# First layer's matmuls: exact fp32 on k 0 and 1 of all weight blocks, fp32 routing and low-rank second factor, other loads in 3 KB rows

**Profiler page.** One profiled execution on the slowest core, in us unless ns is written; L12 is line 12 of the kernel. 1 busy time (PEld: TensorE's weight loads), 2 busy tenths in 40 slices (PEclk: granted clock), 3 DMA queues, 4 the chain that ended last, 5 costly groups with the idle time before them and its releaser, 6 DMA issues.

```text
span 195.2 us, 3670 instructions; the slowest of 8 cores (192.5 to 195.2 us)
## 1 busy us (share of the span) xinstructions
PE 185.3 (95%) x1599; PEld 165.0 (85%) x1599; DVE 72.9 (37%) x171; ACT 41.4 (21%) x78; POOL 2.6 (1%) x19
## 2 busy tenths in 40 slices
PE   7299998998999999999999999999999999999993
PEld 2179998996888888888888888888888888888882
DVE  0149397976312313123132231584735200111101
ACT  3147182108101011010010100554422000000000
POOL 0010000000000000000000000000000000000000
PEclk9759999999999999999999999999999999999999
DMA  4999999910789989999998542000000000000000
GB/s 60 230 292 258 297 307 346 314 60 0 194 266 293 249 289 288 276 288 281 257 304 271 199 122 97 0 0 3 0 0 3 27 27 30 27 27 3 29 27 27
DMA packets 10239, 29.62 MB, mean 152 GB/s; under 512 B 1392, under 2 KB 2928, under 8 KB 10224
## 3 DMA queue, kind: packets, MB, share of 16 engines
q1 hardware_dynamic: 10224, 29.40, 50.2%
HBM read 28.34 MB, written 1.05 MB: 151 GB/s over the span
## 4 chain that ended last, share of the span: by engine, by line
PE 89%; DMA 4%; DVE 4%; issue 0%; ACT 0%; SPq 0%; DVEq 0%
PE banks L325 50%; PE banks L344 25%; DMA w_raw<-W 4%; PE banks L280 3%; PE banks L287 2%; PE banks L289 2%; PE banks L290 2%; PE banks L263 1%; DVE w_lo L416 1%; PE banks L307 1%; PE banks L265 1%; PE banks L309 0%; PE banks L308 0%; DVE y L531 0%; DVE o_sb L576 0%
## 5 line engine op out<-in xcount | busy, mean ns | idle before, releaser
L325 PE MATMUL banks<-y,gu_ring 128*128 128x256 f16 x896 | 98.1, 273 | 1.1 <-DVE y L531 1.1
L325 PEld LDWEIGHTS banks<-y,gu_ring 128*128 128x128 f16 x896 | 87.5, 98 | 11.7 <-issue 1.3
L344 PE MATMUL banks<-h,wd 128*128 128x256 f16 x448 | 49.1, 273 | 0.0
L344 PEld LDWEIGHTS banks<-h,wd 128*128 128x128 f16 x448 | 43.8, 98 | 5.1
L537 DVE SCALAR_TENSOR_TENSOR hf<-banks,y_sc,sg 128x256 f32<-128x256 f32 x28 | 13.5, 483 | 61.2 <-ACT sg L689 61.2
L689 ACT ACTIVATE sg<-banks,y_sc 128x256 f32<-128x256 f32 x28 | 13.2, 472 | 72.9 <-PE banks L325 72.9
L287 PE MATMUL banks<-xs,w_hi 128*128 128x256 f32 x56 | 16.3, 291 | 0.6 <-DVE w_lo L416 0.6
L289 PE MATMUL banks<-xs,w_hi 128*128 128x256 f32 x56 | 15.8, 283 | 0.0
L290 PE MATMUL banks<-xs,w_lo 128*128 128x256 f32 x56 | 15.8, 283 | 0.0
L570 DVE SCALAR_TENSOR_TENSOR o_sb<-banks,h_sc,x_raw 128x256 f32<-128x256 f32 x8 | 3.9, 483 | 29.3 <-PE banks L344 29.3
L287 PEld LDWEIGHTS banks<-xs,w_hi 128*128 128x128 f32 x56 | 10.7, 191 | 0.8 <-DVE w_lo L416 0.8
(11 more groups left out here) (84 smaller groups left out, 69.2 us busy)
## 6 DMA issues: line engine op xcount, KB each, us to landing
gu_ring<-Wgu SPq DMA_DIRECT2D x28, 512.0 KB, 7.2
wd<-Wd SPq DMA_DIRECT2D x8, 896.0 KB, 9.0
w_raw<-W SPq DMA_DIRECT2D x14, 256.0 KB, 10.7
x_raw<-xT SPq DMA_DIRECT2D x4, 256.0 KB, 8.1
outT<-o_sb SPq DMA_DIRECT2D x8, 128.0 KB, 1.9
w_raw<-W SPq DMA_DIRECT2D x4, 128.0 KB, 8.1
a_raw<-AT SPq DMA_DIRECT2D x2, 256.0 KB, 8.1
bt_raw<-BT SPq DMA_DIRECT2D x1, 512.0 KB, 11.9
```

The lines of the kernel that those rows point to most:

```text
L325: mm = MM(bank[:, s * T:(s + 1) * T], w[:, s, k, :], y[:, k, part], start=(at == 0 and part == 1), stop=(k == KC - 1 and part == 0), skip_ ...
L344: mm = MM(bank, wd[:, o, m, :], h[:, m, part], start=(m == ms[0] and part == 1), stop=(m == ms[-1] and part == 0))
```

**Old kernel.**

| what | before |
|---|---|
| median of 3 runs (lowest, highest) | 196.98 us (196.31, 197.75) |
| profiled execution, its own time | 196.97 us |
| span of its slowest core, core 2 | 195.2 us |
| spans of all cores | 192.5 to 195.2 us |
| mean granted TensorE clock, core 2 / core 7 (span 192.6 us) | 0.983 / 1.000 |
| TensorE busy, share of the span | 185.3 us, 95% |
| VectorE / ScalarE busy | 72.9 us / 41.4 us |
| chain that ended last | PE 89%, DMA 4%, DVE 4% |

**Task.**

```
# x: (8, 256, 1024) fp32, one (256, 1024) slice per core
base   = x @ W.T                                    # W (1024, 1024) fp32
logits = x @ Wr.T + 5.0 * one_hot(language_id)      # 8 experts
topw, topi = top_k(logits, 2); weights = softmax(topw)
gates  = sum(one_hot(topi) * weights)
h      = einsum('btd,erd->bter', x, A)              # 8 experts, rank 16
y      = base + 2.0 * einsum('bter,bte,eor->bto', h, gates, B)
out    = x + (silu(y @ W_gate.T) * (y @ W_up.T)) @ W_down.T   # fp16 weights, 1024 -> 3584 -> 1024
```

**Modification.** The plain fp32 products now cover k 0 and 1 of blocks 0 to 3; k 0 and 1 of blocks 4 to 7 come in two pieces of two blocks and stay split; k 2 to 7 of each block come as one piece in rows of 3 KB. x is loaded as k 0 and 1, then k 2 to 7; A in one piece. Routing uses x as loaded and a copy of A and Wr in fp32, one plain fp32 matmul for what were two fp32r ones, and runs after all early pieces, in two parts. The second low-rank factor takes B and the turned h as plain fp32: one matmul a block where there were three. The subtractions and casts that these splits needed are gone, as is the addition of the two routing parts. The language id is converted after the first of the 3 KB pieces has been subtracted, the exponential stands behind the third cast of those pieces, and the zero matmuls are 20 instead of 13. Maxima that covered half of x and W now cover three quarters.

```diff
@@ -38,12 +38,12 @@
 KB = 1024
 X_PAIRS = 4
-A_CUTS = (0, 4, 8)
+A_CUTS = (0, 2, 8)
 SEEN_Y = 6
-QUARTERED = 2
+SINGLE = 4
 GU_SLOTS = 8
 TAIL = 6
-WARM = 13
+WARM = 20
 DIRECT = 4
...
@@ -63,9 +63,9 @@
     assert OC == SEEN_Y + 2
     assert 2 * T == BANK and OC == BANKS and ER == P and KC == 2 * X_PAIRS and HEAD % 2 == 0 and MC % 2 == 0
-    half, quarter = KC // 2, KC // 4
-    PIECES = [(o, 0, quarter) for o in range(QUARTERED)] + [(o, quarter, half) for o in range(QUARTERED)]
-    PIECES += [(o, 0, half) for o in range(QUARTERED, OC)] + [(o, half, KC) for o in range(OC)]
+    head = KC // 4
+    PIECES = [(o, o + 1, 0, head) for o in range(SINGLE)] + [(o, o + 2, 0, head) for o in range(SINGLE, OC, 2)]
+    PIECES += [(o, o + 1, head, KC) for o in range(OC)]
     EARLY = len(PIECES) - OC
     Y_ORDER = (0, 2, 1, 3, 4, 5, 6, 7)
     Y_PARTS = [(0, 2), (2, 4), (4, 5), (5, 6)]
...
@@ -189,33 +184,26 @@
         @block.sync
         def _(sp):
             def load_x(i):
-                sp.dma_start(x_raw[:, 2 * i:2 * i + 2], xT[:, 2 * i:2 * i + 2]).then_inc(d_x[i], 16)
-
-            def load_a(i):
-                ks = slice(A_CUTS[i], A_CUTS[i + 1])
-                sp.dma_start(a_raw[:, ks], AT[:, ks]).then_inc(d_a[i], 16)
+                ks = (slice(0, head), slice(head, KC))[i]
+                sp.dma_start(x_raw[:, ks], xT[:, ks]).then_inc(d_x[i], 16)
             def load_w(i):
-                o, k0, k1 = PIECES[i]
-                sp.dma_start(w_raw[:, o, k0:k1], W[o, :, k0:k1]).then_inc(d_w[i], 16)
+                o0, o1, k0, k1 = PIECES[i]
+                sp.dma_start(w_raw[:, o0:o1, k0:k1],
+                             W[o0:o1, :, k0:k1].rearrange("o p k c -> p o k c")).then_inc(d_w[i], 16)
             load_x(0)
-            load_w(0)
-            load_w(1)
+            for i in range(5):
+                load_w(i)
+            sp.dma_start(wr_raw[:], WrT).then_inc(d_wr, 16)
+            sp.dma_start(a_raw[:], AT).then_inc(d_a, 16)
+            load_w(5)
             load_x(1)
-            for i in range(2, 6):
-                load_w(i)
-            load_a(0)
-            sp.dma_start(wr_raw[:], WrT).then_inc(d_wr, 16)
-            load_w(6)
-            load_x(2)
-            load_x(3)
-            load_a(1)
             sp.dma_start(ids_sb[:], ids.broadcast_to([P, 1])).then_inc(d_ids, 16)
-            for i in range(7, EARLY + 4):
+            for i in range(EARLY, EARLY + 5):
                 load_w(i)
             sp.dma_start(bt_raw[:], BT).then_inc(d_bt, 16)
-            for i in range(EARLY + 4, len(PIECES)):
+            for i in range(EARLY + 5, len(PIECES)):
                 load_w(i)
             def load_gu(m):
...
@@ -245,45 +233,48 @@
         def _(pe):
             MM = nc.tensor.matmul
-            def flat(ap):
-                return ap.rearrange("p a t -> p (a t)")
-
             def warm(count):
                 for _ in range(count):
-                    MM(banks[:, BANKS - 1, :], idle[:, 0:P], idle[:], start=True, stop=True)
+                    MM(banks[:, 1, :], idle[:, 0:P], idle[:], start=True, stop=True)
             def route(part):
-                pe.wait_ge(s_arlo, part + 2)
-                pe.wait_ge(s_xlo, X_PAIRS // 2 * (part + 1))
+                pe.wait_ge(s_wr, 1)
+                pe.wait_ge(s_ar, part + 1)
+                pe.wait_ge(d_x[part], 16)
                 for k in range(A_CUTS[part], A_CUTS[part + 1]):
                     for t in range(TT):
                         at = slice(t * P, (t + 1) * P)
-                        MM(banks[:, t, 0:2 * RC], xs[:, k, 0, at], flat(ar[:, k]), start=(k == 0), stop=False,
-                           skip_group_check=True)
-                        mm = MM(banks[:, t, 0:RC], xs[:, k, 1, at], ar[:, k, 0], start=False, stop=(k == KC - 1),
-                                skip_group_check=True)
+                        mm = MM(banks[:, t, 0:RC], x_raw[:, k, at], ar[:, k], start=(k == 0), stop=(k == KC - 1))
                 if part:
                     mm.then_inc(s_route, 1)
-            def base(i, ks=None):
-
-                o, k0, k1 = PIECES[i]
+            def base(i):
+
+                o0, o1, k0, k1 = PIECES[i]
+                if i < DIRECT:
+                    pe.wait_ge(d_w[i], 16)
+                    pe.wait_ge(d_x[0], 16)
+                else:
+                    pe.wait_ge(s_wlo, i - DIRECT + 1)
+                for o in range(o0, o1):
+                    mm = (exact if i < DIRECT else split)(o, k0, k1)
+                return mm
+
+            def exact(o, k0, k1):
+                first = k0 == 0 and (o >= 4 or o % 2 == 0)
+                for k in range(k0, k1):
+                    mm = MM(y_at(o), w_raw[:, o, k, :], x_raw[:, k], start=(first and k == 0), stop=False,
+                            skip_group_check=True)
+                return mm
+
+            def split(o, k0, k1):
                 out = y_at(o)
                 first = k0 == 0 and (o >= 4 or o % 2 == 0)
-                if i < DIRECT:
-
-                    pe.wait_ge(d_w[i], 16)
-                    pe.wait_ge(d_x[k0 // 2], 16)
-                    for k in range(k0, k1):
-                        MM(out, w_raw[:, o, k, :], x_raw[:, k], start=(first and k == 0), stop=False,
-                           skip_group_check=True)
-                    return None
-                pe.wait_ge(s_wlo, i - DIRECT + 1)
-                if k1 <= half:
-                    pe.wait_ge(s_xlo, (k1 + 1) // 2)
-                for k in (ks or range(k0, k1)):
+                for k in range(k0, k1):
+                    if o == 0 or k0 == 0:
+                        pe.wait_ge(s_xlo, k // 2 + 1)
                     MM(out, w_hi[:, o, k, :], xs[:, k, 0], start=(first and k == 0), stop=False,
                        skip_group_check=True)
                     MM(out, w_hi[:, o, k, :], xs[:, k, 1], start=False, stop=False, skip_group_check=True)
...
@@ -300,13 +291,10 @@
             def lora(o):
                 if o == 0:
-                    pe.wait_ge(s_htl, 1)
-                    pe.wait_ge(s_btlo, 1)
-                out = y_at(o)
-                at = slice(o * P, (o + 1) * P)
-                MM(out, bt_hi[:, at], hgT[:, 0], start=False, stop=False, skip_group_check=True)
-                MM(out, bt_hi[:, at], hgT[:, 1], start=False, stop=False, skip_group_check=True)
-                MM(out, bt_lo[:, at], hgT[:, 0], start=False, stop=True, skip_group_check=True).then_inc(s_y, 1)
+                    pe.wait_ge(s_ht, 1)
+                    pe.wait_ge(d_bt, 16)
+                MM(y_at(o), bt_raw[:, o * P:(o + 1) * P], hgT[:], start=False, stop=True,
+                   skip_group_check=True).then_inc(s_y, 1)
             def gate_up(m):
                 pe.wait_ge(d_gu[m % GU_SLOTS], 16 * (m // GU_SLOTS + 1))
...
@@ -347,23 +335,19 @@
             pe.wait_ge(s_idle, 1)
             warm(WARM)
-            for i in range(6):
-                base(i)
+            for i in range(EARLY):
+                mm = base(i)
+                if i == EARLY - 1:
+                    mm.then_inc(s_half, 1)
             route(0)
-            base(6)
             route(1)
-            for i in range(7, EARLY):
-                mm = base(i)
-            mm.then_inc(s_half, 1)
-            base(EARLY)
-            base(EARLY + 1)
-            base(EARLY + 2, range(half, half + quarter))
+            for o in range(4):
+                base(EARLY + o)
             turn()
-            base(EARLY + 2, range(half + quarter, KC))
-            base(EARLY + 3)
-            for o in range(4):
+            base(EARLY + 4)
+            for o in range(5):
                 lora(o)
-            for o in range(4, OC):
+            for o in range(5, OC):
                 if o == SEEN_Y:
                     pe.wait_ge(s_halfmax, 1)
...
@@ -428,11 +397,12 @@
             def x_max():
-                V.tensor_reduce(mx[:, 0, MX_X:MX_X + 1], x_raw[:, half:KC], AX.XY, ALU.max,
+                V.tensor_reduce(mx[:, 0, MX_X:MX_X + 1], x_raw[:, head:KC], AX.XY, ALU.max,
                                 apply_absolute_value=True).then_inc(s_xmax, 1)
             def b_max():
+                dve.wait_ge(d_bt, 16)
                 V.tensor_reduce(b_part[:], bt_raw[:, SEEN_Y * P:OC * P], AX.X, ALU.max,
                                 apply_absolute_value=True).then_inc(s_bmax, 1)
                 dve.wait_ge(s_bmax, 1)
...
@@ -476,7 +446,6 @@
                 for t in range(TT):
                     step(V.max_index(top_at[:, t, :], top[:, t, :], logit[:, t, :]))
-                step(V.tensor_tensor(hg[:], banks[:, 0:TT, 0:ER], rl[:, :, 0:ER], ALU.add))
                 step(V.tensor_copy(at_f[:], top_at[:, :, 0:TOP_K]))
                 iota = experts[:].unsqueeze(1).broadcast_to([P, TT, E])
                 for i, gate in enumerate((gate_1, gate_2)):
...
@@ -582,38 +547,28 @@
```

(151 more changed lines are left out.)

**Effect.** Slower: a run takes 10.5% more time than it did.

The changed kernel takes 218.42 us (four runs, 218.35 to 218.50) against 197.37 us: 1.105 times as long, interval 1.096 to 1.115. In every run of it, the profiled one included, four of the eight cores have a mean granted TensorE clock of 0.86, and these cores set the time; such a clock is therefore told here as part of the result. A fifth run, of 217.83 us, shows the same on cores 0, 1, 4 and 5.

A forecast was written before the change was run, and what follows sets the result against it. Two chains, TensorE and VectorE, were taken to bound the start of gate and up; TensorE's 2.7 - 0.9 - 0.5 left 1.3 us, taken as about 1.5: 197.0 - 1.5 = 195.5 us, range 193.8 to 197.1.

The forecast's parts named there:

- The step that failed: After y is scaled and split, from the gate and up products on, everything was claimed to be TensorE at full clock.
- the clock would hold: At the first fp32 products, seven more zero matmuls shorten the idle time, so full clock was expected: 2.7 us back.
- the half clock that the prediction did watch for: Granted clock of 0.50 at the first fp32 products on core 2, after 3.7 us idle; the products took 6.3 us.
- a pure cost of 2.7 us: Time at the first eight fp32 products that full clock was to give back: from 6.3 us to 3.6 us.
- The way to slower that was named: Turn of h waits 3 us for gates behind three longer subtractions, clock dips: about 198.5 us; over 1% slower, chance 0.12.
- Eight plain products: First fp32 products on TensorE: 0.45 us each at full clock, 3.6 us for eight.
- The low-rank factor: Second low-rank factor on TensorE: from 24 passes to 32, costing 0.9 us more.
- Routing: Routing in plain fp32 on TensorE: a third more columns, +1.2 us, taken as +0.5 because short matmuls overlap better.
- The second two-block piece: Early piece now loaded behind all of A: a wait of about 1 us, partly covered by work waited for later anyway.
- the first three: TensorE terms: 2.7 us back at the first products, less 0.9 for low-rank and 0.5 for routing, leaving 1.3 us.
- The chain through VectorE that ends in the scale of y: Subtractions go, maxima grow by about 1.3 us; the chain shortens by some 2 us and does not hold TensorE back.

**Why the prediction was wrong.**

The prediction was 195.5 us, a small gain; the kernel became 10.5% slower.

- **The step that failed** is the sentence that everything behind the scaling of y is TensorE at full clock, with the hope that the clock would hold once the idle time ahead of the first products was filled. It held for 12 us. Then four of the eight cores fell from a granted clock of 1.00 to 0.81 and stayed there until 175.5 us on the slowest. Between 60 and 160 us the slowest did 767 matmuls where a core that kept full clock did 921; that rate costs 27 us over 163 us, about as much as the spans of the two differ (216.1 against 190.1 us). This is the main cause of the measured time, and it is shown in the trace of the changed kernel itself. The sum had no term for such a drop, and the profile before showed no level but 1.00 and 0.50; the half clock that the prediction did watch for is gone from the first products, as it expected.
- **What sets it off** is the head of the changed kernel, its zero matmuls and the first products behind them: plain fp32 products on real data, without a break, at full clock, begun at 7.0 to 9.3 us on all cores. With them written as split fp32r products, beginning at 8.3 to 10.7 us, the kernel took 193.3 us and none of four runs lost the clock. With nothing but an unbroken head put into the kernel before (x loaded ahead, 26 zero matmuls), three of five runs took 218 to 227 us, where thirteen runs of that kernel on the same chip took 196 to 198 us. The number of zero matmuls is not the cause: 13 instead of 20 left 218 us in three of four runs, and 20 in the kernel before left its time at 196.7 us. Half of the plain products were enough in three of four runs; with zeros between the eight one run in ten lost the clock.
- **What stays open** is whether and why the early start matters. With the same unbroken products begun at 12.8 to 13.8 us instead of 7 to 9, behind 46 zero matmuls, the kernel took 197.1 us and one of eleven runs lost the clock; but so did one of thirteen runs of the kernel before on that chip, and no run beside it began the products early. Whether the later time, the longer run of zeros, the chip or the way the cores line up does this was not separated. In the two profiled runs with the drop it came to pairs of neighbours that both had the unbroken products and began them 0.1 to 1.1 us apart; each core's trace counts from its own first instruction, and starts as close were also seen without a drop.
- **The warning in the profile before** was misread. Its stretch at 0.50 and its waits between the first products looked like a pure cost of 2.7 us. On most cores of that run the plain fp32 products ran at 0.50 or were broken by waits, and the run with an unbroken head shows that this mattered. That filling them could cost anything was not weighed. The way to slower that was named, gates behind three longer subtractions and a clock that dips all the same, did not occur; its 198.5 us is 195.5 + 3, and so leaves out the 2.7 us of the dip.
- **The terms of the sum, on the cores at full clock, were near.** Eight plain products took 3.62 us where 3.6 was forecast (6.28 before). The low-rank factor was said to cost 0.9 us more; one product took 0.43 us, eight 3.44 against 24 x 0.12 = 2.88, so about 0.6 more. Routing was said to cost 0.5 us more and took 3.71 us, as before. The second two-block piece was waited for 1.11 us on core 2, where about 1 was forecast. In the forecast the first three add up to a gain of 1.3 us on TensorE; why it then took 1.5 was not said.
- **One term was too small.** The chain through VectorE that ends in the scale of y was taken to shorten by some 2 us, and the sum kept the wait between the two layers. On core 2 the scale came at 38.64 us instead of 43.63, ahead of the last low-rank product, so that wait, 1.13 us, vanished as well. The slowest of the cores that kept full clock ended 191.0 us after its start, 4.2 us before the slowest core of the kernel before (195.2), not 1.5; with the split head the time itself fell by 3.7 us, to 193.3. So the range, 193.8 to 197.1 us, missed the gain too, and not only the drop.

The Trainium skill, "TensorE: Matmul & The Clock Gate", section "Seeing it yourself", tells of a limit on peak current that gives a die 13/16 of the clock "once three cores of a die run dense matmuls", that is held while the load lasts and that depends on the data, zeros not tripping it. The trace agrees on the level (0.81, and 13/16 is 0.8125), and the runs do not speak against the part on the data (one run in ten with zeros between the products). They differ in that one pair of each die fell in the profiled run, and a single pair in some runs of other variants, though in others it was all four cores of one die; that all eight cores of the kernel before run dense matmuls at 1.00 from 60 to 160 us and beyond; and that the clock came back at 175.5 us with 40 us of matmuls still to do.

**What to carry to other kernels.**

Look at the clock of every core before any other row: here a gain of 4 us on four cores and a loss of 21 us on the other four came from one edit, and the busy share on the page of the slowest core, 98% for TensorE, shows nothing of it. The clock row of that page shows the drop, but not that four cores were spared. When a start-up on all eight cores is made denser, treat the kind of the first real matmuls as a risk of its own: the same change with split products in the head took 193.3 us against 197.0. Repeat such a kernel several times and on more than one chip, since with most variants the drop came in some runs and not in others.

**What the runs showed of the hardware.**

- The granted clock has, besides 1.00 and 0.50, a level of 0.81, and it came to pairs of neighbouring cores (0 and 1, 2 and 3, 4 and 5, 6 and 7): both of a pair had it for equally long, 163.1 us on cores 0 and 1, 161.2 us on cores 4 and 5 in the profiled run of the changed kernel. The pairs changed from run to run; in many runs both pairs of one die fell, in some only one pair.
- A core at 0.81 did 0.833 of the matmuls of a core at 1.00.
- Chips differ. On one the kernel before lost part of its clock in all seven runs (203 to 221 us). There the clock of the changed kernel with 46 zero matmuls fell in stretches: cores 4 to 7 were held at 0.81 four times for about 15 us each, in the one run profiled.
- Plain fp32 products late in the kernel did no harm: with the head split, the fp32 routing (3.9 us busy) and the fp32 low-rank products (4.1 us busy) ran at full clock: the mean clock of every core was 0.998 to 1.000 in all four runs.
